# Interleaving the query-key matmuls of two heads in windowed attention

**Trace summary.** The page is one execution under the profiler, slowest core; times in us unless marked ns, Lnnn a source line. Parts: engine busy times, 40 slices in busy tenths (PEclk is TensorE's granted clock), DMA queues, the critical chain, the costliest instruction groups (busy, mean ns, idle before and its releaser), DMA issues.

```text
span 3429.1 us, 38179 instructions; the slowest of 8 cores (3413.0 to 3429.1 us)
## 1 busy us (share of the span) xinstructions
PE 3195.1 (93%) x15274; PEld 1489.1 (43%) x15274; DVE 1055.9 (31%) x1812; ACT 524.5 (15%) x665; POOL 312.7 (9%) x311
## 2 busy tenths in 40 slices
PE   3679999789999999999999999999999999999993
PEld 0534455234444444444444444444444444444441
DVE  3323455422242223222322232233223322332232
ACT  2100374012101110121022002100110022012200
POOL 0410000101101110110011001100110011001001
PEclk6579755889999999999999999999999999999996
DMA  3233001433306330642063216313541433153105
GB/s 120 86 32 43 1 2 26 57 48 37 37 1 86 37 31 1 87 42 25 12 81 37 25 30 70 37 19 48 54 41 13 68 38 38 13 74 38 19 25 172
DMA packets 310573, 150.15 MB, mean 44 GB/s; under 512 B 285296, under 2 KB 287728, under 8 KB 306296
## 3 DMA queue, kind: packets, MB, share of 16 engines
q0 software_dynamic: 304016, 113.84, 29.6%
q10 hardware_dynamic: 2304, 16.78, 1.5%
q1 hardware_dynamic: 4080, 17.09, 1.5%
HBM read 252.53 MB, written 8.45 MB: 76 GB/s over the span
## 4 chain that ended last, share of the span: by engine, by line
PE 91%; DMA 3%; DVE 2%; POOLq 2%; issue 1%; ACT 1%; POOL 0%; DVEq 0%; ACTq 0%; SPq 0%
PE pd L769 26%; PE pb L811 26%; PE pd L775 26%; PE pd L598 3%; PE pd L512 2%; DMA xs<-xT 2%; PE pb L628 2%; PE pd L545 2%; POOLq L213 2%; PE pd L694 1%; PE pb L512 1%; PE pd L409 1%; POOLq L232 0%; PE pb L694 0%; DVE st_d L354 0%
## 5 line engine op out<-in xcount | busy, mean ns | idle before, releaser
L769 PE MATMUL pd<-xn,w0sl 128*128 128x512 bf16 x4096 | 969.2, 379 | 2.0 <-POOLq L213 2.0
L775 PE MATMUL pd<-xn,w1sl 128*128 128x512 bf16 x4096 | 967.6, 379 | 0.0
L811 PE MATMUL pb<-act,W2T 128*128 128x512 bf16 x4096 | 885.3, 379 | 14.7 <-DVE act L790 14.7
L790 DVE SCALAR_TENSOR_TENSOR act<-pd,b0cols,sil 128x512 bf16<-128x512 f32 x512 | 384.4, 751 | 1388.9 <-ACT sil L784 1388.9
L784 ACT ACTIVATE sil<-pd,b1cols 128x512 bf16<-128x512 f32 x512 | 351.7, 687 | 2199.9 <-PE pd L775 2199.9
L811 PEld LDWEIGHTS pb<-act,W2T 128*128 128x128 bf16 x4096 | 400.2, 98 | 499.8 <-issue 18.4
L769 PEld LDWEIGHTS pd<-xn,w0sl 128*128 128x128 bf16 x4096 | 401.0, 98 | 486.5 <-issue 4.2
L775 PEld LDWEIGHTS pd<-xn,w1sl 128*128 128x128 bf16 x4096 | 400.8, 98 | 483.5 <-issue 0.5
L816 DVE TENSOR_TENSOR tmpb<-pb,gwb 128x512 f32<-128x512 f32 x256 | 177.1, 692 | 525.5 <-PE pb L811 525.5
L192 POOL DMA_DIRECT2D w0sl<-w0T x128 | 112.1, 876 | 1619.3 <-PE pd L775 1541.0
L818 DVE TENSOR_TENSOR SUM<-SUM,tmpb 128x512 bf16<-128x512 bf16 x256 | 180.5, 705 | 19.7 <-issue 0.9
(11 more groups left out here) (87 smaller groups left out, 760.7 us busy)
## 6 DMA issues: line engine op xcount, KB each, us to landing
w0sl<-w0T POOLq DMA_DIRECT2D x128, 256.0 KB, 4.5
w1sl<-w1T POOLq DMA_DIRECT2D x128, 256.0 KB, 5.5
W2T<-w2T POOLq DMA_DIRECT2D x8, 4096.0 KB, 31.5
xs<-xT SPq DMA_DIRECT2D x12, 1024.0 KB, 6.9
xs<-xT ACTq DMA_DIRECT2D x12, 1024.0 KB, 6.6
qksl<-wqkvT POOLq DMA_DIRECT2D x16, 256.0 KB, 4.4
gwb<-gw_scratch POOLq DMA_DIRECT2D x8, 512.0 KB, 32.4
outT<-ob ACTq DMA_DIRECT2D x4, 1024.0 KB, 5.8
```

The source lines that it names most:

```text
L769: step("tensor", lambda t, s=slot, dt=dt, tc=tc, par=par: t.matmul(pb[par * 2][:], w0sl[s][:, dt * 128:(dt + 1) * 128], xn[dt][:, tc * 512 ...
L775: h_mm_done[(e, ht)] = step("tensor", lambda t, s=slot, dt=dt, tc=tc, par=par: t.matmul(pb[par * 2 + 1][:], w1sl[s][:, dt * 128:(dt + 1) * ...
L790: act_evac[(e, i)] = step("vector", lambda v, ht=ht, tc=tc, par=par, bcol=bcol: v.scalar_tensor_tensor(out=act[ht][:, tc * 512:(tc + 1) * ...
L811: b_last_mm = step("tensor", lambda t, ht=ht, dt=dt, tc=tc, bk=bk: t.matmul(pb[bk][:], W2T_sb[:, ht * D + dt * 128:ht * D + dt * 128 + 128 ...
```

**Starting point.**

| what | value |
|---|---|
| time, median of 2 runs | 3439.32 us (3427.18 to 3451.45) |
| profiled execution, its own time | 3430.99 us |
| span of the profiled core (slowest of 8, 3413.0 to 3429.1) | 3429.1 us |
| mean granted TensorE clock of the cores | 0.926 to 0.929 |
| TensorE matmuls busy | 3195.1 us (93% of the span) |
| VectorE busy | 1055.9 us (31%) |
| ScalarE busy | 524.5 us (15%) |
| dots matmuls, 480 | 123.5 us busy |
| exponentials, 128 | 135.5 us busy |
| V matmuls, 960 | 74.0 us busy |

**Reference program.**

```python
qkv = (x @ w_qkv.T + b_qkv).reshape(b, n, 3, h, hd).transpose(2, 0, 3, 1, 4)
...
dots = jnp.einsum('bhgqd,bhgkd->bhgqk', qw, kw) * SCALE
...
attn = jax.nn.softmax(dots, axis=-1)
out = jnp.einsum('bhgqk,bhgkd->bhgqd', attn, vw)
...
x = x + attention(layernorm(x)) + experts(layernorm(x))
```

**Change tried.** The dots of iterations `s` and `s+1` (an even and an odd head of one window) are issued by one function, which first waits for both PSUM tiles and then alternates the matmuls of the two heads. The main loop takes two iterations at a time: two exponentials, the dots of the next two heads, the V matmuls of these two. The exponential, the V matmuls, the buffers and all other stages stay.

```diff
--- before.py
+++ after.py
@@ -584,22 +584,34 @@
     dots_done_l = {}
     exp_done_l = {}
 
-    def emit_dots(it):
-        g, h, klist = iters[it]
-        par = it % 3
-        pt = h // 2
-        po = (h % 2) * 64
-        nk = len(klist)
-        if it >= 3:
-            rec.wait("tensor", cs, dots_free[par])
-        dd = 0
-        for j, kt in enumerate(klist):
-            dst = pd[par][:, j * 256:(j + 1) * 256]
-            dd = step("tensor", lambda t, d=dst, pt=pt, po=po, kt=kt, g=g: t.matmul(
-                d, kT[pt][po:po + 64, kt * 128:(kt + 1) * 128],
+    def emit_dots_pair(it0, it1):
+        mms = []
+        for it in (it0, it1):
+            g, h, klist = iters[it]
+            par = it % 3
+            if it >= 3:
+                rec.wait("tensor", cs, dots_free[par])
+            pt = h // 2
+            po = (h % 2) * 64
+            for j, kt in enumerate(klist):
+                mms.append((it, par, pt, po, j, kt, g, len(klist)))
+        seq = []
+        a = [m for m in mms if m[0] == it0]
+        b = [m for m in mms if m[0] == it1]
+        for i in range(max(len(a), len(b))):
+            if i < len(a):
+                seq.append(a[i])
+            if i < len(b):
+                seq.append(b[i])
+        for (it, par, pt, po, j, kt, g, nk) in seq:
+            last = (j == nk - 1)
+            dd = step("tensor", lambda t, par=par, pt=pt, po=po, j=j, kt=kt, g=g: t.matmul(
+                pd[par][:, j * 256:(j + 1) * 256],
+                kT[pt][po:po + 64, kt * 128:(kt + 1) * 128],
                 qT[pt][po:po + 64, g * 256:(g + 1) * 256],
-                start=True, stop=True), ct if j == nk - 1 else None) or dd
-        dots_done_l[it] = dd
+                start=True, stop=True), ct if last else None)
+            if last:
+                dots_done_l[it] = dd
 
     def emit_exp(it):
         g, h, klist = iters[it]
@@ -644,12 +656,14 @@
                 cv if qi == 1 else None, dr=True) or ev
         av_free[it % 2] = ev
 
-    emit_dots(0)
-    for it in range(NIT):
-        emit_exp(it)
-        if it + 1 < NIT:
-            emit_dots(it + 1)
-        emit_av(it)
+    emit_dots_pair(0, 1)
+    for s in range(0, NIT, 2):
+        emit_exp(s)
+        emit_exp(s + 1)
+        if s + 2 < NIT:
+            emit_dots_pair(s + 2, s + 3)
+        emit_av(s)
+        emit_av(s + 1)
 
     if debug_upto == "p2a":
         finish_debug(AO[:8])
```

**Estimate beforehand.** TensorE at its low clock was taken to bound the attention stage; afterwards a 2.34 us ring per pair would. Savings of 34 us and about 7 us, together 41 of some 3435, gave 3394 us, range 3374 to 3436.

**Effect.** The edit saved 1.8% of the run time.

The changed kernel took 3370.07 us (median) against 3428.66 us for the kernel before: ratio 0.9822, 95% interval [0.9803, 0.9841], 58.6 us between the medians. Executions in which the four cores of one die ran slower than the others are left out of every ratio here; the medians count them, which moves none by over 1.5 us, and a trace of such an execution is read on a core of the other die.

What follows compares the result with a forecast made beforehand.

Steps and rivals of the forecast that it cites:

- its sum: Attention stage: 34 us from 48 four-tile pairs plus about 7 us from 16 edge pairs, 41 us off some 3435.
- the 51 us at which it capped the gain: Attention stage: were the clock to rise too, ScalarE's 135.5 us caps the gain at about 51 us, short of 2%.
- the overlap's 41: Attention stage: two heads' dots side by side in about 0.98 us, saving 41 us over all pairs.
- a ring of exponential, hop, dots, hop: Attention stage: next pair's dots wait for this pair's first exponential, the next exponential for those dots; 2.34 us per pair.
- hop: Attention stage: 0.10 us from dots' end to exponential's start; the other hop estimated at the same size.
- the likeliest case: Whole kernel: a time within 2% of the kernel before, chance 0.93, with 3394 us predicted.
- The starting point: Whole kernel before the change: taken as some 3435 us, from which the saving was subtracted.
- The rival: Attention stage: halves do not overlap, 3.2 us per pair against 3.04, 10 us more, 3449 us; slower, chance 0.02.

**Why the prediction was wrong.**

**The main cause.** The gain comes from the dots of an even and an odd head running side by side in the two halves of the array. With the two heads of a pair taken from the same half, and all else as changed, the kernel took 3424.94 us (ratio 0.9985) against 3370.07 us. The overlap pays twice. It shortens the dots of two heads from 1.86 to 1.04 us at the 1.2 GHz level, and in this kernel the granted clock then rises to 2.4 GHz for most of the stage. The overlap with the clock at the low level throughout the stage (dots on 32 of each head's 64 rows) gave 3386.25 us, 42 us of the 58.6; the clock gave the rest. The step of the prediction that failed is the clock: its sum kept TensorE at the low level, and the 51 us at which it capped the gain with a risen clock were too few (it gave a rise some 10 us beyond the overlap's 41; it was worth 16).

| two heads of four key tiles | low clock (0.50) | high clock (1.00) |
|---|---|---|
| no overlap, heads one by one | 3.04 us; 3428.66 us in all | 2.30 us; ratio 0.9870 (dots on 128 rows) |
| no overlap, heads paired | 3.01 us; 3424.94 us (same half) | 2.28 us; 3381.05 us (dots on 128 rows) |
| overlap, heads paired | 2.36 us; 3386.25 us (dots on 32 rows of a half) | 2.01 us; 3370.07 us (the change; high for most of the stage) |

With dots on 128 rows each matmul sums the products of two heads, so the array is filled and none can run beside another; with dots on 32 rows each sums half of a head's products. What each is worth depends on the other: counted from a clock that is already high, the overlap takes off 11 us (3381.05 to 3370.07 us).

**Right: what bounds the stage.** The prediction said that TensorE sets the pace there, 1.52 us per head, with the exponential waiting 0.41 us for each head's dots. Either remedy for TensorE took over 40 us off: the overlap at the low clock 42 us, the high clock without overlap (the kernel before with dots on 128 rows, ratio 0.9870) 45 us.

**Right: the overlap and its price.** It put two heads' dots at about the 0.98 us of one and a ring of exponential, hop, dots, hop at 2.34 us per pair. In the changed kernel's low-clock stretches and in the kernel with dots on 32 rows the pair took 2.36 us and the eight dots 1.04 us. The forecast of 41 us for this stands against a measured 42.

**The alternation turned out not to be needed.** The prediction said that the change alternates the dots of two heads on different halves and that this sets them side by side. The halves are needed, the alternation is not: with the alternation alone undone the kernel took 3368.86 and 3370.98 us, so having both heads' dots next to each other, with no V matmuls between, is enough.

**Wrong: the clock was left out of the likeliest case.** The sum kept TensorE at the low clock to the end. On the slowest core the changed kernel's clock went to 1.00 after three overlapped pairs with four key tiles, and the stage averaged 0.81 to 0.91 over the cores. That is the term of the sum that was missing: 3386.25 - 3370.07 = 16 us. With it the overlap's 42 us become the measured 58.6.

**Wrong: the cap on what a risen clock could add.** The prediction did weigh a rise and held it to be worth little: ScalarE's 135.5 us of exponentials would cap the gain near 51 us, and 2.22 us per pair. Nearly all of those were durations of exponentials that stood alone. Seven in a row took 7.14 us in the changed kernel: with 1.11 us for the last, that is 1.005 us from start to start for the six before it. So the pair's floor is 2.01 us, the 128 exponentials were busy 124.0 us, and the gain was 58.6 us. A group's busy time is a floor only for instructions that do not overlap when packed.

The Trainium skill, page "ScalarE: Activation LUTs", section "What ACT_TABLE_LOAD costs", states that activations issued back to back overlap by about 93 ns. The trace agrees: 1.11 us for one alone against 1.005 us from start to start in the row of seven, an overlap of about 0.10 us.

The trace of the kernel before held the same price: at the start of its stage (ScalarE, core 2) two exponentials of three key tiles in a row took 1.69 us, where one alone took 0.90 us.

```profile
382.39 1.69 ACT L611 ACTIVATE exp<-pd,c_shift 128x768 bf16<-128x768 f32 x2 [201.50 <-PE pd L598]
...
390.48 0.90 ACT L611 ACTIVATE exp<-pd,c_shift 128x768 bf16<-128x768 f32 x1 [0.30 <-PE pd L598]
```

**The starting point.** The sum began at 3435 us; the kernel before took 3428.66 us in the comparison. These 6 us and the nearly 18 by which the gain was too small put the forecast of 3394 us 24 us too high, and 3370.07 us lies 4 us under the lower bound of 3374. From the right start the same range would just have held the result, but by luck: the clock and the cap would have been wrong all the same. The slower case of 3449 us was counted from yet another start, near 3439 us.

**The rival.** The way to end slower, halves that do not overlap, was worked out as 3.2 us per pair, a ring in which the next pair's dots wait for this pair's first exponential and the next exponential for those dots. With both heads on one half it was 3.01 us, ratio 0.9985: slightly faster than before. The sum let the exponential wait for the end of all eight dots, 1.90 us and a hop of 0.10. It waits only for the last of its own head, the seventh: it began 445.69 - 443.94 = 1.75 us after the dots did.

The Trainium skill, page "TensorEngine Tiling (Array Packing)", section "Key Properties", states that different tiles can execute weight loads and matmuls in parallel. This case agrees: eight dots on two halves lasted 1.04 us, on one half 1.86 us, both at the 1.2 GHz level.

**What to carry to other kernels.**

When a matmul uses half of the rows, put work for the other half directly next to it, with nothing between that needs all rows; the order within the burst mattered nothing here. In the kernel before, V matmuls on all rows and a wait for an exponential stood between the dots of two heads, and no run tells which of the two kept them apart. When the engine that sets the pace runs at the lower clock level, price the change at both levels, and look for a stretch at either level in the trace to read the price from. For the floor that the next engine sets take the spacing of its instructions when they are packed, not the sum of their durations when each waits.

**What the runs showed of the hardware.**

A TensorE that was nearly always busy was not granted the high clock here. In the kernel before it was busy 183.4 of 187.0 us at 0.51; with the same order and counts, but dots that read 128 rows in place of 64, it was busy 72.2 of 100 us at 1.00. With dots on 32 rows of each half, side by side, the clock stayed at 0.50; with 64 rows of each half side by side it was mostly at 1.00, with falls back to 0.50 in between (from 429.35 to 431.72 us one pair took 2.37 us again). The overlap alone did not bring the high clock even in the changed kernel: in its first window pairs with three key tiles ran side by side too, six dots in 0.82 us, and the clock stood at 0.50 from 385 us until three pairs of the next window had run. The kernels with 128 and 32 rows also put other numbers through the exponential and the V matmuls, and no run separates that from the rows in use.

Two runs of matmuls on different halves overlapped even when all four of one head stood ahead of the four of the other in the kernel: their starts came in twos 0.02 to 0.03 us apart, the twos 0.11 us apart. The Trainium skill, page "TensorE: Matmul & The Clock Gate", section "Part 3: Packing small matmuls — row/col tiling", says that matmuls start in strict program order. The measured starts do not fit that order, unless something ahead of the engine changes it, which no run here tells apart.

What remains open is why the clock of the changed kernel falls now and then inside the stage, at other places on other cores.
